# A node's own product of the mixing, made one tile per lap of the interaction step

### What is the reference?

```python
for s in range(3):
    sn = nodes[senders]
    rn = nodes[receivers]
    edge_inputs = concatenate([edges, sn, rn], axis=1)          # 3 + 256 + 256
    h = relu(edge_inputs @ W1e[s] + b1e[s])
    h = layer_norm(h, ge[s], oe[s])
    messages = h @ W2e[s] + b2e[s]
    agg = segment_sum(messages, receivers)
    node_inputs = concatenate([nodes, agg], axis=1)             # 256 + 256
    h2 = relu(node_inputs @ W1n[s] + b1n[s])
    h2 = layer_norm(h2, gn[s], on[s])
    nodes = h2 @ W2n[s] + b2n[s]
```

### What was edited?

The table stages multiply by W0 and WA only. The product by WB moves into the interaction's laps 1 to 25, one tile per lap. In the first turn of a lap ScalarE writes the normalised tile to `staged`; in the second TensorE turns it; in the third ScalarE copies it from PSUM; in the fourth TensorE multiplies it by WB; in the sixth VectorE adds the bias and writes it to `KEEP`; in the seventh it adds the scaled bias of the messages. The mixing then adds its own product to `KEEP` in one operation where it had two. Laps 1 to 25 and lap 26 become two loops. The third bfloat16 part of the receivers' table, which had overwritten `KEEP`, now lies in `Y`.

```diff
+def turns_laps(eng, total, ring, depth, step, until, beside):
+    for v in range(ring):
+        step(v, v % ring, lambda lag: v >= lag)
+    end = total - total % ring
+    for first, last in ((1, until), (until, end // ring)):
+        with eng.Fori(first, last) as lap:
+            for r in range(ring):
+                step(lap * ring + r, r, lambda lag: True)
+                if last == until:
+                    beside(lap, r)
+    for v in range(end, total + depth):
+        step(v, v % ring, lambda lag: 0 <= v - lag < total)
...
             if k < 2:
                 return BTB[0:P, bass.ds(t * 2 * D + k * D, D)]
-            return KEEPB[:, bass.ds(t * 2 * D, D)]
+            return YB[:, bass.ds(t * 2 * D, D)]
...
-                turns(act, UNITS, OHS, OHS, 5, edge_net)
+                def stage_mix(lap, r):
+                    if r == 0:
+                        act.activation(staged[:, 0, :], tile(KEEP if s else X, lap - 1), ACT.Identity if s else ACT.Relu,
+                                       bias=MB[:, bass.ds(lap - 1, 1)], scale=RS[:, bass.ds(lap - 1, 1)]
+                                       ).then_inc(mix_staged, 1)
+                    if r == 2:
+                        act.wait_ge(mix_turned, s * T + lap)
+                        act.wait_ge(mix_made, s * T + lap)
+                        act.activation(hT[:, 0, :], psum[0][:, 0:2 * P], ACT.Copy).then_inc(mix_turned_in, 1)
+                turns_laps(act, UNITS, OHS, 5, edge_net, T + 1, stage_mix)
...
                     dve.tensor_tensor(wide[:, r, 0:D], product(r, 0), bias(7), ALU.add)
-                    dve.tensor_tensor(tile(Y, t), product(r, 1), bias(1), ALU.add)
...
-                turns(dve, UNITS, OHS, OHS, 7, edge_net)
+                def draw_own_mix(lap, r):
+                    if r == 5:
+                        dve.wait_ge(mix_made, s * T + lap + 1)
+                        dve.tensor_tensor(tile(KEEP, lap - 1), psum[1][0:P, 0:D], bias(1), ALU.add).then_inc(mix_half, 1)
+                    if r == 6:
+                        await_nets(dve, s)
+                        dve.wait_ge(mix_half, s * T + lap)
+                        dve.scalar_tensor_tensor(tile(KEEP, lap - 1), bias(4), CNT[:, bass.ds((lap - 1) * 2 + 1, 1)],
+                                                 tile(KEEP, lap - 1), ALU.mult, ALU.add).then_inc(mix_drawn, 1)
+                turns_laps(dve, UNITS, OHS, 7, edge_net, T + 1, draw_own_mix)
                 dve.wait_ge(acc_done, q + UNITS)
-                await_nets(dve, s)
+                dve.wait_ge(mix_drawn, 1 + T * (s + 1))
...
                 def draw_mix(t, r):
-                    cb.link(dve.scalar_tensor_tensor(tile(KEEP, t), bias(4), CNT[:, bass.ds(t * 2 + 1, 1)],
-                                                     product(r, 0), ALU.mult, ALU.add))
-                    return dve.tensor_tensor(tile(KEEP, t), tile(KEEP, t), tile(Y, t), ALU.add)
+                    return dve.tensor_tensor(tile(KEEP, t), tile(KEEP, t), product(r, 0), ALU.add)
...
-            project("l3in", [W0, WB, WA])
+            project("l3in", [W0, None, WA])
...
+                def own_mix(lap, r):
+                    if r == 1:
+                        pe.wait_ge(mix_staged, s * T + lap)
+                        for c in range(2):
+                            ins = pe.transpose(psum[0][:, c * P:(c + 1) * P], staged[:, 0, c * 128:(c + 1) * 128],
+                                               IDENT[0:P, 0:P])
+                        ins.then_inc(mix_turned, 1)
+                    if r == 3:
+                        pe.wait_ge(mix_turned_in, s * T + lap)
+                        pe.wait_ge(mix_drawn, s * T + lap)
+                        for c in range(2):
+                            ins = pe.matmul(psum[1][0:P, 0:D], hT[:, 0, c * P:(c + 1) * P], Wc(WB, c), start=(c == 0),
+                                            stop=(c == 1))
+                        ins.then_inc(mix_made, 1)
+                turns_laps(pe, UNITS, OHS, 6, edge_net, T + 1, own_mix)
                 await_nets(pe, s)
                 project(f"mix{s}", [WD])
                 if s < S3 - 1:
                     await_tables(pe, s + 1)
-                    project(f"next{s}", [W0, WB, WA])
+                    project(f"next{s}", [W0, None, WA])
```

More of the change, by code:

```diff
@@ L230, in build @@
         edge_w = free_b[0:AK, RING * G * AK:RING * G * AK + D]
-        BTB, KEEPB = BT[:, :].bitcast(BF16), KEEP[:, :].bitcast(BF16)
+        BTB, YB = BT[:, :].bitcast(BF16), Y[:, :].bitcast(BF16)
         edge_in = WE[0:AK, :]
@@ L327, in build @@
         rooted = sem("rooted")
+        mix_staged = sem("mix_staged")
+        mix_turned = sem("mix_turned")
+        mix_turned_in = sem("mix_turned_in")
+        mix_made = sem("mix_made")
+        mix_half = sem("mix_half")
+        mix_drawn = sem("mix_drawn")
         made = sem("made")
@@ L1647, in draw_low @@
                 return low
+            dve.sem_inc(mix_drawn, 1)
             link(dve.memset(bias(7), 0.0))
@@ L1716, in mix_stats @@
                         taken[t - 5] = ca.mark(dve.bn_stats(ST[:, 6 * ((t + 1) % 2):6 * ((t + 1) % 2) + 6], tile(KEEP, t - 5)))
-                project(f"mix{s}", None, 0, draw_mix, 1, stat=mix_stats)
+                project(f"mix{s}", None, 0, draw_mix, 0, stat=mix_stats)
                 ca.await_(ca.n)
@@ L1759, in step @@
                         for j, W in enumerate(weights):
+                            if W is None:
+                                continue
                             place = psum[2 + o][0:P, j * D:(j + 1) * D] if j < 2 else psum[4 + o][0:P, 0:D]
@@ L1934, in _ @@
             await_tables(pe, 0)
-            project("l3in", [W0, WB, WA])
+            project("l3in", [W0, None, WA])
+            pe.sem_inc(mix_made, 1)
             for s in range(S3):
@@ L1959, in edge_net @@
                             pe.matmul(place, own_T, BTB[0:P, bass.ds(t * 2 * D + D, D)], start=False, stop=False)
-                            pe.matmul(place, own_T, KEEPB[:, bass.ds(t * 2 * D, D)], start=False, stop=False)
+                            pe.matmul(place, own_T, YB[:, bass.ds(t * 2 * D, D)], start=False, stop=False)
                             ins = pe.matmul(place, tring[0:AK, k, (2 * G + g) * 128:(2 * G + g + 1) * 128], edge_w, start=False, stop=True)
@@ L1967, in _ @@
                 tiles = Tiles(mybir.EngineType.PE, DTILE, 2, OHS)
-                turns(pe, UNITS, OHS, OHS, 6, edge_net)
+                def own_mix(lap, r):
[13 more added lines that the diff above has]
+                turns_laps(pe, UNITS, OHS, 6, edge_net, T + 1, own_mix)
                 await_nets(pe, s)
```

### Where does the old version spend its time?

One profiled execution on the slowest core, in us unless ns is written; L12 is line 12 of the kernel. 1 busy time (PEld: TensorE's weight loads), 2 busy tenths in 40 slices (PEclk: granted clock), 3 DMA queues, 4 the chain that ended last, 5 costly groups with the idle time before them and its releaser, 6 DMA issues.

```text
span 5552.2 us, 100946 instructions
## 1 busy us (share of the span) xinstructions
PE 4083.8 (74%) x20544; PEld 2844.1 (51%) x20545; DVE 3798.6 (68%) x12562; ACT 2442.2 (44%) x7085; POOL 3552.1 (64%) x3691
## 2 busy tenths in 40 slices
PE   4776666888766666777777777777787777877777
PEld 2335555655545454444444446555565555655555
DVE  8998876777765555333566656777766777667776
ACT  1139887784432222000111112555565555655555
POOL 3777767777457775777567771577725777257772
PEclk6786666778878888666699998999999999999999
DMA  6037756666946664333245541466625666256662
GB/s 217 22 90 214 208 180 184 154 158 169 145 133 184 183 184 125 104 105 105 84 116 131 131 131 45 128 183 181 182 76 146 183 182 180 74 152 182 182 181 72
DMA packets 625440, 802.76 MB, mean 145 GB/s; under 512 B 306447, under 2 KB 461320, under 8 KB 625285
## 3 DMA queue, kind: packets, MB, share of 16 engines
q0 software_dynamic: 166784, 419.68, 26.7%
q1 hardware_dynamic: 393708, 294.33, 18.3%
q10 hardware_dynamic: 64792, 87.10, 5.6%
HBM read 637.90 MB, written 161.27 MB: 144 GB/s over the span
## 4 chain that ended last, share of the span: by engine, by line
DVE 24%; issue 20%; POOL 18%; PE 15%; DMA 10%; ACT 6%; DVEq 5%; ACTq 0%; SPq 0%; POOLq 0%
POOL gat L736 18%; DMA gat<-rows,DIDX 6%; DVE msg L1687 6%; PE ps L1762 6%; DVE small L1679 6%; PE ps L1816 5%; DVEq L396 4%; ACT small L975 3%; PE ps L1752 2%; DMA gat<-rows_h,SIDX 2%; DVE wide L1375 1%; PE ps L1860 1%; DVE KEEP L1256 1%; DVE KEEP L1257 1%; DVE KEEP L1259 1%
## 5 line engine op out<-in xcount | busy, mean ns | idle before, releaser
L736 POOL DMA_INDIRECT gat<-rows,DIDX x2640 | 2526.7, 957 | 1444.4 <-issue 712.1
L1286 DVE TENSOR_TENSOR ACC<-ps,ACC 125x256 f32 (+2 forms) x1540 | 635.5, 413 | 847.1 <-PE ps L1816 597.0
L1816 PE MATMUL ps<-msg,ohw 128*125 128x258 f32 (+1 forms) x3520 | 1005.2, 410 | 9.4 <-ACT ohw L965 9.1
L1816 PE MATMUL ps<-gat,oh 128*125 128x256 f32 x1760 | 719.6, 550 | 362.1 <-DMA gat<-rows,DIDX 259.7
L1816 PEld LDWEIGHTS ps<-gat,oh 128*125 128x125 f32 x1760 | 420.6, 265 | 585.0 <-issue 314.2
L1816 PEld LDWEIGHTS ps<-msg,ohw 128*125 128x125 f32 x3520 | 637.9, 201 | 92.3 <-ACT ohw L965 12.8
L1958 PE MATMUL ps<-BT,DH 125*128 x1320 | 367.1, 278 | 404.7 <-DVE msg L1687 279.8
L888 ACT ACTIVATE msg<-oh,gat 128x125 f32<-128x125 f32 x1760 | 522.1, 385 | 223.0 <-DMA gat<-rows_h,SIDX 174.3
L965 ACT ACTIVATE ohw<-DH,small 128x125 f32<-128x125 bf16 x1320 | 454.6, 392 | 336.0 <-DVE small L1674 332.7
L971 ACT ACTIVATE msg<-msg 128x512 f32<-128x512 f32 x660 | 415.7, 630 | 376.8 <-DVE msg L1687 376.8
L1836 PE MATMUL ps<-IDENT,msg 128*125 128x128 f32 x1760 | 394.4, 394 | 199.9 <-ACT msg L888 118.5
(11 more groups left out here) (299 smaller groups left out, 6755.7 us busy)
## 6 DMA issues: line engine op xcount, KB each, us to landing
DH<-turned_of SPq DMA_DIRECT2D x660, 192.0 KB, 2.7
spill<-gat SPq DMA_DIRECT2D x220, 260.0 KB, 3.0
gat<-spill ACTq DMA_DIRECT2D x220, 260.0 KB
gat<-rows,DIDX POOLq DMA_INDIRECT x2640
turned_of<-msg SPq DMA_DIRECT2D x220, 192.0 KB, 2.1
by_dst<-msg SPq DMA_DIRECT2D x20, 792.0 KB, 16.8
ohT<-by_dst SPq DMA_DIRECT2D x220, 64.0 KB, 2.2
BT<-in_edge_attr SPq DMA_DIRECT2D x50, 250.0 KB
```

The lines of the kernel that those rows point to most:

```text
L736: pool.indirect_dma_start(gat[:, r, g, 0:width], None, table, bass.IndirectOffsetOnAxis(ap=index[:, v * G + g:v * G + g + 1], axis=0)).the ...
L1286: dve.tensor_tensor(A[:, bass.ds(t * aw, width)], psum[6 + r % 2][0:P, 0:width], A[:, bass.ds(t * aw, width)], ALU.add).then_inc(acc_done, 1)
L1816: ins = pe.matmul(psum[6 + r % 2][0:P, 0:width], lhs(g), rhs(g), start=(g == 0), stop=(g == G - 1))
```

### How fast was the old version?

| what | value |
| --- | --- |
| median of 3 runs | 5561.68 us (5557.15 to 5566.94) |
| the profiled execution's own time, and its span | 5553.95 us, 5552.2 us |
| busy share of the span | PE 74%, DVE 68%, POOL 64%, ACT 44% |
| interaction of step 0, window 3560 to 4080 us | PE 400.0, DVE 392.2, POOL 383.6, ACT 310.4 us of 520, granted clock 1.00 |
| mixing of step 0, window 4087 to 4123 us | PE 31.0, DVE 30.9, ACT 26.7 us of 36, granted clock 0.97 |
| tables of step 1, window 4125 to 4180 us | PE 54.0, ACT 29.4, DVE 24.9 us of 55, granted clock 0.95 |
| one lap of eight units, at 4486.86, 4507.13 and 4527.40 us in the chain | 20.27 us |
| GpSimd, from one gather to the next | 1.25 us, two gathers for a unit |

### What did the forecast say?

The prediction took the time as a sum of stages with different limits: TensorE in the tables, a VectorE-ScalarE ring in the interaction. Tables and mixings save 58 us, the interaction adds 36: 22 us less, 5540 us, range 5512 to 5568.

### Did it help?

Faster: a run takes 0.95% less time than it did.

The changed kernel takes 5510.23 us, the median of four runs (5504.67 to 5514.38), where the kernel before takes 5563.14 us beside it. The ratio is 0.9905, with an interval from 0.9891 to 0.9919, so it is 53 us faster by the medians. The profiled execution has a span of 5502.8 us, 49.4 us less than before.

What follows compares the result with a forecast made beforehand.

Steps and rivals of the forecast that it cites:

- the table stages are TensorE's, and that a third of their matmuls is worth about 19 us in each of the later two: Tables next0 and next1: TensorE never stands at 2.81 us a tile; without WB about 2.05 us, 19 us less each.
- the next limit at 2.05 us a tile: Table stages: without WB TensorE needs about 1.95 us, but VectorE's round trip for storing senders' rows holds a tile at 2.05 us.
- the first table stage gives 10 us: First table stage: 10 us less, because it also carries VectorE work of the layer before.
- the mixing gives 3.5 us a stage: Three mixing stages: one VectorE operation of 0.48 us goes, TensorE needs 1.29 us; 2.5 us plus a shorter tail each.
- a lap of the interaction grows by 0.4 us and entering a second loop costs 6 us: Interaction: about 0.4 us more a lap, 30 us over 75 laps, plus about 6 us for entering a second loop three times.
- the surcharge beyond the gap: Interaction: VectorE's two new operations fall into gaps; their register work and waits cost perhaps 0.1 to 0.2 us each.
- The surcharge for TensorE: Interaction: WB's 1.03 us on TensorE overruns its gap by 0.64 us and can delay the accumulation by 0.1 us.
- The strongest way to the other side: Interaction: nothing fits the gaps; each lap pays 0.42 + 0.48 us and 0.4 us register work, 98 us in all; 5602 us.

### Why the prediction had the direction right and the size wrong

The main cause: the product by WB left stages in which TensorE was the limit for one in which every engine had idle time in the right places. The tables' tile went from 2.81 us to 2.25 us and less, 51.8 us over the three table stages by the traces. With that work the three interactions last 4.3 us longer than before, and 7.0 us longer than in the same kernel without it. With TensorE's four matmuls put back in the tables alone, and all else as changed, the kernel took 5558.03 us (ratio to before 0.9999), so the gain is theirs. With the own product left out of the interaction it took 5504.29 us (ratio 0.9907), against 5510.23 us (ratio 0.9905) for the changed kernel, so the insertion costs almost nothing. The forecast was 5540 us, 22 us less than before; the changed kernel is 53 us faster by the medians.

- **That the table stages are TensorE's, and that a third of their matmuls is worth about 19 us in each of the later two: right, a little too high.** They gave 16.2 and 16.9 us. The forecast had the next limit at 2.05 us a tile, set by the storing of rows. It came at 2.25 us in the tables of step 1 and 2.18 us in those of step 2, set by a ring through TensorE and ScalarE: product, first copy and store, second copy, copy of the turned tile, staging, transposition. The idle time of VectorE for the stored rows is still in the trace, 0.9 to 1.3 us before its first operation of a tile, but the chain does not go through it. The Trainium skill, in "Perfetto Trace Analysis" under "Optimization Strategy", says that a kernel can have several regimes with different contended engines and that interleaving them may help. The trace agrees in part: the tables had TensorE busy for 54.0 of 55 us, and the interaction for 400.0 of 520 us. By busy time it led in both, but only in the tables was it the limit.
- **That the first table stage gives 10 us: mis-sized, it gave 18.7 us.** I had held it back by VectorE's work for the layer before. The chain before shows TensorE there at 2.59 us of matmuls and 0.22 us of transposition a tile, as in the others; only after the change does VectorE enter its chain, at about 2.12 us a tile.
- **That the mixing gives 3.5 us a stage: mis-sized, it gave 1.0 and 0.9 us in the first two, and the last stretch of the kernel, which holds the third, became 0.6 us longer.** The steady pace did not move (2.79 and 2.77 us for two tiles). The operation removed was VectorE's, and the ring there is TensorE's and ScalarE's. Most of the gain is the tail after the start of the last matmul, which is 0.6 and 0.7 us shorter.
- **That a lap of the interaction grows by 0.4 us and entering a second loop costs 6 us, together 36 us: this is the step that failed.** The traces show 4.3 us over all three interactions. With the own product left out of the laps and the two loops kept, a steady lap has the same length in steps 0 and 2 (20.24 and 20.26 us) and is 0.08 us shorter in step 1 (20.28 against 20.36 us). The same run prices the second loop: its interactions last 1697.4 us in all, where those of the kernel before, with one loop, last 1700.1 us, so the 6 us do not show. The mechanism was the one forecast: VectorE idles 0.42 us in seven of a lap's eight turns for ScalarE's root, TensorE 0.39 us for the sum. What was wrong was the surcharge beyond the gap: 0.1 to 0.2 us for the register work and waits of each inserted operation, a figure that came from no row of a trace. The reciprocals stay 2.33 us apart across both, although the operations carry register instructions. The Trainium skill describes in "Perfetto Trace Analysis", under "DVE / Act Engine Instruction", that the sequencer pushes an instruction into a wait queue and can then decode the next one. The trace is in keeping with that: the register instruction of each inserted operation takes 75 ns on VectorE's queue, and no VectorE idle time stands before any of the 150 inserted operations. The surcharge for TensorE was wrong too. The forecast let the 1.03 us of WB overrun its gap by 0.64 us and delay the accumulation by 0.1 us. TensorE's next unit started 0.31 us late and the one behind it was in step again. The accumulation did start 0.14 us later in that turn, but the delay fell into VectorE's wait for the root, which shrank from 0.42 to 0.25 us.
- **The strongest way to the other side, in which nothing fits into the gaps and the kernel ends at 5602 us, did not come.** A part of it can be forced. With both VectorE operations in one turn of the lap the kernel took 5541.9 us, 31.7 us more than with one in each of two turns. A steady lap grows by 0.43 to 0.50 us there. And with three further VectorE operations of 0.4 us in three other turns it took 5510.2 us, as if they were not there.

The sum with the measured terms, 51.8 + 1.9 - 4.3 = 49.4 us, is the difference of the two profiled spans; the forecast's was 58 - 36 = 22 us. Of the error, 32 us is what the interaction was charged too much; the tables gave 4 us more than forecast and the mixings about 9 us less. That the total missed by 27 us and not by more is thus in part luck: the mixings' miss goes against that of the interaction. What the 0.08 us of a lap of step 1 is stays open. It lies in VectorE's pause at the turn of the lap, which is 2.11, 2.19 and 2.08 us in the three steps of the changed kernel and 2.11 us in step 1 of the kernel before. In step 1 it is 2.10 us with three more VectorE operations, so it does not follow the amount of work. Nor is it known where in the first and last laps the rest of the 4.3 us lies.

### What carries over to other kernels?

Look for work that binds in one stage and would fall into waits in another. Price it by the period of the ring there and not by its length: work up to the size of the wait cost nothing here, in every turn that had one. Work beyond it is paid on the engine that closes the ring, unless a later wait takes it up before another engine needs the result, as it did for TensorE's overrun of 0.31 us. So spread small pieces over different turns; here the same two VectorE operations cost about 0 us in two turns and 31 us in one. Before crediting an operation taken away, look in the chain for its engine: VectorE's operation taken from the mixing, and its drawing taken from the tables, moved about 2 us each over the whole kernel.

### What did the runs show of the hardware that was not expected?

The register instruction of an inserted VectorE operation (75 ns on its queue) cost nothing visible while earlier work was in the engine. A dependent pair of VectorE operations joined by a semaphore showed 0.16 us of idle time between them. GpSimd's gather kept its step of 1.25 us in all kernels, but for one step of a lap. With three more VectorE operations in the lap its wait for VectorE fell from 9.9 us to 6.1 us in 400 us of step 1, and one step of each lap took 1.46 us instead, much as in steps 0 and 2 of the changed kernel; no run here explains that. VectorE's pause of 2.1 us at the turn of each lap stands behind a load of registers that takes 1.8 us on its queue, in every kernel here; it is VectorE's longest pause of a lap, and no edit moved it by more than 0.1 us.
